# Looked-up features placed tile by tile in the block in front, in a recommendation tower

## What was changed

In the list, "place" is split in two: "bottom" (VectorE's copy of the bottom feature) stays at the start of the block, and "place" (ScalarE's copy of looked-up features) of the first three tiles of blocks 2 and 3 stands behind chunks of the block in front: behind chunk 1 of its third tile, chunk 3 of its third tile and chunk 1 of its fourth. The steps of the dense layers begin one chunk later. The pairs' load stands right behind the last stores of a block. The stores of a tile stand ahead of the loads of the bottom feature and of the parked features in SyncE's queue. The assumed length of a gather falls from 14 to 13, which puts turns earlier in the list.

```diff
-LENGTH = {"lookup": 38, ..., "turn": 5, "place": 0}
-GATHER_LENGTH = 14
+LENGTH = {"lookup": 38, ..., "turn": 5, "place": 0, "bottom": 0}
+GATHER_LENGTH = 13
...
+PLACED_AFTER = {("gram", b * BLOCK_TILES + q, j): (b + 1) * BLOCK_TILES + k
+                for b in range(1, BLOCKS - 1) for k, (q, j) in enumerate(((2, 1), (2, 3), (3, 1)))}
+PAIRS_CHUNKS = TILE_CHUNKS + 2
...
-            places[TILE_CHUNKS + 1 + i] = steps + places[TILE_CHUNKS + 1 + i]
+            places[PAIRS_CHUNKS + i] = steps + places[PAIRS_CHUNKS + i]
...
-        steps += [("place", first + q, 0) for q in range(BLOCK_TILES)]
+        steps += [("bottom", first + q, 0) for q in range(BLOCK_TILES)]
+        steps += [("place", first + q, 0) for q in range(BLOCK_TILES) if first + q not in PLACED_AFTER.values()]
...
             steps.append(chunk)
+            if chunk in PLACED_AFTER:
+                steps.append(("place", PLACED_AFTER[chunk], 0))
...
-PAIRS_AFTER = {("gram", (b + 1) * BLOCK_TILES, 1): b for b in range(BLOCKS - 1)}
+PAIRS_AFTER = {("gram", (b + 1) * BLOCK_TILES - 1, TILE_CHUNKS - 1): b for b in range(BLOCKS - 1)}
...
+                    if y == TILE_CHUNKS - 1:
+                        store_products(x)
                     if b < BLOCKS - 1 and (q, y) == (2, 3):
                         load_bottom(b + 1)
                     if PARKED_FROM - 1 <= b < BLOCKS - 1 and (q, y) == (0, 3):
                         load_looked(b + 1)
-                    if y == TILE_CHUNKS - 1:
-                        store_products(x)
...
-                elif kind == "place":
+                elif kind == "bottom":
                     fill_slot0(x)
```

More of the change, by code:

```diff
@@ L88, in groups_of @@
     return [min(GROUP, n - g) for g in range(0, n, GROUP)]
-LENGTH = {"lookup": 38, "gram": 16, "layer1": 27, "layer2": 52, "output": 15, "turn": 5, "place": 0}
-GATHER_LENGTH = 14
+LENGTH = {"lookup": 38, "gram": 16, "layer1": 27, "layer2": 52, "output": 15, "turn": 5, "place": 0, "bottom": 0}
+GATHER_LENGTH = 13
 GATHER_START = 60
 LOOKED_UP_IN = ((1, 2, 3), (), (), ())
+PLACED_AFTER = {("gram", b * BLOCK_TILES + q, j): (b + 1) * BLOCK_TILES + k
+                for b in range(1, BLOCKS - 1) for k, (q, j) in enumerate(((2, 1), (2, 3), (3, 1)))}
+PAIRS_CHUNKS = TILE_CHUNKS + 2
 def products_and_others():
```

## The computation

```python
e = jnp.stack([tbl_f[ids[:, f]] for f in range(26)], axis=1)     # (2048, 26, 128), written out in full there
all_emb = jnp.concatenate([r_bottom_output[:, None, :], e], axis=1)
gram = jnp.einsum('bfd,bgd->bfg', all_emb, all_emb)
z = gram[:, _TRIU_I, _TRIU_J]                                    # 351 pairs of 27 features
h = jnp.concatenate([z, r_bottom_output], axis=1)                # (2048, 479)
h = jnp.maximum(h @ W_top1 + b_top1, 0.0)                        # 512
h = jnp.maximum(h @ W_top2 + b_top2, 0.0)                        # 256
y = h @ W_top3
```

## Where the time went without the edit

| what | value |
|---|---|
| time, median of 3 (lowest to highest) | 413.88 us (412.3 to 414.49) |
| the profiled execution: its time, its span | 412.91 us, 411.1 us |
| TensorE products, busy | 371.1 us (90%) |
| VectorE, ScalarE busy | 245.7 us (60%) each |
| GpSimd busy | 269.2 us (65%) |
| mean granted TensorE clock | 0.975 |

### Its profile

One profiled execution on the slowest core, in us unless ns is written; L12 is line 12 of the kernel. 1 busy time (PEld: TensorE's weight loads), 2 busy tenths in 40 slices (PEclk: granted clock), 3 DMA queues, 4 the chain that ended last, 5 costly groups with the idle time before them and its releaser, 6 DMA issues.

```text
span 411.1 us, 6405 instructions
## 1 busy us (share of the span) xinstructions
PE 371.1 (90%) x2300; PEld 315.3 (77%) x2300; DVE 245.7 (60%) x398; ACT 245.7 (60%) x350; POOL 269.2 (65%) x266
## 2 busy tenths in 40 slices
PE   1999989999999999999896999758999488998986
PEld 1777768888888888888794888747879486877975
DVE  3899998998999999999324322224333015322442
ACT  4678899999999797987571324712333631325222
POOL 5788877777778777777777777773656777600020
PEclk9999999999999999999998999997999798999999
DMA  8789877778567467745498233496323562212110
GB/s 208 214 238 240 212 211 223 206 181 225 144 171 213 134 185 201 215 114 137 118 169 314 56 91 95 115 189 237 82 66 87 119 122 56 53 34 55 53 39 0
DMA packets 40650, 59.88 MB, mean 146 GB/s; under 512 B 15817, under 2 KB 27467, under 8 KB 40236
## 3 DMA queue, kind: packets, MB, share of 16 engines
q1 hardware_dynamic: 32136, 42.09, 38.1%
q0 software_dynamic: 8320, 16.87, 16.9%
q10 hardware_dynamic: 164, 0.52, 0.4%
HBM read 48.67 MB, written 10.79 MB: 145 GB/s over the span
## 4 chain that ended last, share of the span: by engine, by line
PE 77%; DMA 8%; ACT 6%; DVE 5%; SPq 2%; issue 2%; ACTq 0%; DVEq 0%
PE gram L543 21%; PE acc L516 17%; PE acc L517 16%; PE acc L548 6%; PE acc L549 5%; PE acc L550 5%; PE turned L528 5%; DMA pairs<-square 4%; DMA table_raw<-in_tbl 2%; ACT features L674 2%; PE acc L587 2%; SPq L376 1%; DVE pairs_lo L786 1%; ACT features L621 1%; DMA square<-products 1%
## 5 line engine op out<-in xcount | busy, mean ns | idle before, releaser
L492 POOL DMA_INDIRECT rows<-in_tbl,index x256 | 266.1, 1040 | 91.0 <-issue 76.0
L754 DVE TENSOR_SCALAR onehot<-wanted,row_number 125x513 fp32r<-125x513 int32 (+1 forms) x250 | 148.7, 667 | 1.2 <-PE acc L517 1.1
L516 PE MATMUL acc<-onehot,table_hi 125*128 125x512 f32 x320 | 130.7, 408 | 11.2 <-DVE onehot L754 9.1
L517 PE MATMUL acc<-onehot,table_lo 125*128 125x512 f32 x320 | 127.6, 399 | 0.0
L543 PE MATMUL gram<-features 128*108 128x104 f32 x1024 | 113.3, 266 | 10.9 <-ACT features L621 8.6
L543 PEld LDWEIGHTS gram<-features 128*108 128x108 f32 x1024 | 110.2, 182 | 15.8 <-ACT features L621 9.5
L516 PEld LDWEIGHTS acc<-onehot,table_hi 125*128 125x128 f32 x320 | 61.1, 191 | 26.9 <-issue 9.9
L609 DVE COPY products<-gram 107x832 f32<-107x832 f32 x32 | 32.7, 1023 | 72.9 <-PE gram L543 72.6
L517 PEld LDWEIGHTS acc<-onehot,table_lo 125*128 125x128 f32 x320 | 61.5, 192 | 12.8
L648 ACT ACTIVATE onehot<-distance,row_number 125x512 fp32r<-125x512 f32 x70 | 50.8, 726 | 15.1 <-PE acc L517 12.9
L609 ACT COPY products<-gram 107x832 f32<-107x832 f32 x32 | 27.4, 855 | 41.6 <-PE gram L543 41.6
(11 more groups left out here) (40 smaller groups left out, 271.6 us busy)
## 6 DMA issues: line engine op xcount, KB each, us to landing
table_raw<-in_tbl SPq DMA_DIRECT2D x19, 448.0 KB
wanted<-in_onehot_ids SPq DMA_DIRECT2D x30, 256.5 KB, 4.9
square<-products SPq DMA_DIRECT2D x64, 84.5 KB
parked<-staged SPq DMA_DIRECT2D x20, 256.0 KB, 3.3
looked<-parked SPq DMA_DIRECT2D x2, 2560.0 KB, 14.7
rows<-in_tbl,index POOLq DMA_INDIRECT x256, 4.1
wanted<-in_onehot_ids SPq DMA_DIRECT2D x10, 256.0 KB, 4.3
bottom<-in_xT SPq DMA_DIRECT2D x4, 256.0 KB, 4.3
```

The source lines that it names most:

```text
L492: pool.indirect_dma_start(out=rows[:, t % ROWS_RING, f, :], out_offset=None, in_=gathered[f], in_offset=bass.IndirectOffsetOnAxis(ap=index ...
L516: pe.matmul(to, table_hi[0:ROW_PARTS, v % HIGH_RING, c, :], of, start=(c == 0), stop=False)
L517: last = pe.matmul(to, table_lo[0:ROW_PARTS, v % LOW_RING, c, :], of, start=False, stop=(c == CHUNKS - 1))
L754: dve.tensor_scalar(onehot[0:ROW_PARTS, c, 0:columns(n)], ids_of(n, slice(0, ROW_PARTS)), row_number[0:ROW_PARTS, c:c + 1], None, ALU.is_e ...
```

## Forecast, written ahead of the run

Behind the lookups TensorE was taken to set the pace, idling between blocks. Gains of 3, 4 and 2 us make 9 off; 413.9 less 9 plus 3.5 given back is 408.5 us, between 404 and 413.

## Measured

The kernel now needs 2.8% less time.

| what | before | after |
|---|---|---|
| time, median of 4 (lowest to highest) | 413.74 us (412.3 to 414.49) | 402.56 us (400.14 to 407.25) |
| ratio to before | | 0.9718, 95% interval 0.9667 to 0.9768 |
| the profiled execution: its time, its span | 412.91 us, 411.1 us | 407.25 us, 405.4 us |
| TensorE products, busy | 371.1 us (90%) | 370.7 us (91%) |
| GpSimd busy | 269.2 us (65%) | 272.2 us (67%) |

The change makes the kernel 11.2 us faster.

What follows compares the result with a forecast made beforehand.

Steps and rivals of the forecast that it cites:

- the gain of the last block: At the last block's start: 4 us gained, like the third block's changeover, with the slower clock included.
- the 3.5 us given back: Losses set against the 9 us: 1 us for placements between copies of products, 2 to 3 us for earlier turns.
- The 2.25 and 5.88 us at the starts vanish, and part stays as a wait for pairs: Starts of blocks 2 and 3: waits vanish; in the earlier changeover about 5 us stay of 8.1, 3 us gained.
- The first changeover gains 2 us by its one chunk more: First changeover, where TensorE waited 3.30 us for pairs: one more chunk ahead of the layers gains 2 us.
- The six placements between copies of products cost 1 us: On ScalarE: six moved placements of 1.4 us now stand between copies of products, costing 1 us.
- Turns outrun the gathers at tiles 10 to 13: 2 to 3 us: Tiles 10 to 13 are turned just as rows land, GpSimd issuing only 17 gathers in 20 us: 2 to 3 us lost.
- Moving the pairs' issue changes nothing, the parked features' load behind it perhaps 0.8 us: The pairs' issue already waited for stores only; parked features' load behind it may bring their split from 278.6 to 277.8 us.

## Review

### Why the prediction was wrong, and what the change does

The prediction gave 408.5 us, a gain of 5.4; the kernel took 402.56 us, a gain of 11.2. Its mechanism held in the main: TensorE idles where one block ends and the next begins, and the way of the pairs (the products of features, stored to memory and loaded again for the dense layers) sets when the next dense layers can start. Two terms of its sum did not hold: the gain of the last block and the 3.5 us given back.

**The main cause** is the later start of the layers. Behind the last chunk of a block its products are stored, loaded again and split, and the first product with pairs comes 15 to 18 us behind the issue of those stores wherever TensorE is there in time. What shortens a changeover is work done in that stretch. The later start of the layers puts one more chunk of 1.6 us into it, in each of three changeovers. With that part alone undone the kernel took 409.27 us, 6.7 us longer, with 14.1 us of waits for pairs in place of 9.3. With the placements and the turns undone, so that the later layers and the new order of SyncE's queue (a tile's stores ahead of the loads for later blocks) were left, it took 404.71 us, 8.1 us under the kernel before on the same chip. By these medians it is the larger share of the gain. The later layers were not run without the new queue order; with that order alone undone, two of four executions were as fast as the changed kernel.

**The second cause** acts at the start of the last block alone. There a bunch of four placements (ScalarE's copies of looked-up features, 4.95 us) stood ahead of copies of turned rows that TensorE needed at once; it waited 5.88 us, and its next 64 products took 8.5 us. Moving the placements or moving the turns takes most of it away: either one left as it was before, alone, cost nothing that could be measured (403.13 and 401.6 us), with a wait of 2.2 us there, while with both left as before the wait was 5.86 us and the last block took 88.5 us against 81.0 to 84.6 us. What both together cost in time, some 3 us, is within the noise. The placements moved alone in the kernel before brought 4.5 us.

Point by point:

- "The 2.25 and 5.88 us at the starts vanish, and part stays as a wait for pairs": they did vanish. In the third block 4.80 us of wait for pairs stayed where the sum had about 5, and the block was 2.9 us shorter where it had 3. The placements are not what brought this: moved alone in the kernel before they turned 8.1 us of waits there into 7.4, and put back in the changed kernel they left the block no longer (55.0 for 55.8 us).
- "The first changeover gains 2 us by its one chunk more": 1.9 us in the profiled execution. Part of that agreement is luck. The wait of 3.30 us for pairs went whole, and a wait of 1.95 us with slower products behind it came, as splitting "place" puts the four placements of block 1 in a row. The sum had nothing for that.
- "The last block gains 4 us alike, slower clock included": this term was too small. It is 6.1 us in the profiled execution, of which 0.9 are turns done earlier, and 8 to 10 us in three of the experiments that kept the later layers (81.0 to 82.5 us for 90.7). The cleanest of these has the turns where they were, so that its last block holds the same work as before: 82.5 us, 8.2 less. There all waits of TensorE fall from 13.5 to 8.2 us and its products take 72.2 us in place of 75.4, at a granted clock of 1.00 in place of 0.94. The sum had taken the last block by analogy with the block in front. In the kernel before TensorE came late there, and so did the split of the pairs, behind a late copy of products on VectorE: the first product with pairs came 21.8 us behind the stores' issue, with five further waits in that changeover, of 0.66, 0.69, 1.45, 0.17 and 0.26 us. So more stood above the floor than in the block in front. In the profiled execution of the changed kernel waits of 1.01 and 4.52 us took their place.
- "The six placements between copies of products cost 1 us": no such cost. TensorE never waited for a copy of products in the changed kernel's second half.
- "Turns outrun the gathers at tiles 10 to 13: 2 to 3 us": the mechanism was named, and put in the wrong stretch. Behind 200 us TensorE waited for no row. In the lookups, which fill the first half of the kernel together with block 0, it did: 6.3 us in the profiled execution, and block 0 ended 5.2 us later. Of the three other traces with the same early turns two have such waits, of 6.1 and 7.3 us, and block 0 ends 5.9 and 6.3 us later in them; the third has none, and block 0 ends 1.4 us later. One of those with the waits still took only 403.59 us. With the turns put back the time was 401.6 us, so what the turns cost as a whole is not resolved from zero.
- "Moving the pairs' issue changes nothing, the parked features' load behind it perhaps 0.8 us": with the order of SyncE's queue put back alone the kernel took 404.82 us, too spread to tell. The transfer of pairs in the second changeover fell from 8.59 to 6.26 us, and with the old order put back it took 6.95.

So the first step that failed is the last block's gain of 4 us, which measured 6.1 to 9.7 us. The second is the give-back of 3.5 us: it was about nothing in the stretch that it was charged to. What the early turns cost stands in the lookups, for which the sum had nothing: there block 0 ended 1.4 to 6.3 us later.

The clock had fallen behind the longest waits: in the kernel before, the granted clock was 0.89 between 260 and 290 us, about the wait of 5.88 us, and the nine products with pairs behind it came 0.43 us apart where later ones come 0.23 us apart, the levels of 1.2 and 2.4 GHz. These nine cost 1.8 us beyond the wait. The Trainium skill, TensorE: Matmul & The Clock Gate, section "HAM oscillation — how this bites in real kernels", describes the same: waits on data let the clock fall again and again, and each costs more than the wait. The trace agrees. Behind waits of about 2 us the runs show both: 64 products took 8.14 us behind a wait of 1.95 us in the changed kernel, and 6.63 us behind one of 1.93 us in the kernel with SyncE's queue put back.

```profile
260.00:290.00 30.00, 21.87 (x162) 19.52 (x162) 9.97 (x19) 11.52 (x14) 18.55 (x20) 0.89 0.72 179
```

(The kernel before, one stretch: start and end; length; busy us and count of TensorE, its weight loads, VectorE, ScalarE, GpSimd; granted clock; DMA share; GB/s.) How the idle time is cut up may matter as well: with the placements put back, the second changeover had waits of 2.26 and 1.02 us in place of one of 4.80, and the clock granted between 262 and 292 us was 0.94 where the changed kernel's was 0.89. That may be one more reason why putting them back cost nothing; it is one pair of traces.

### What to carry to other kernels

Where results go through memory and come back, measure from the last producer to the first consumer, and count what work stands between; a stall taken away in front of that floor comes back at the floor. Where work arrives later than the floor, as in the last block here, it does not come back, so look at each such place by itself. Two edits that remove the same stall look worthless when each is undone alone, so undo them together before calling either one spare. A step split in two can move its neighbours, so compare the whole list before and after. When a list is reordered by an assumed rate, look for its waits in the part of the program where the real rate is lowest, not only where the change is aimed.

### What the runs showed of the hardware

The gathers hold their pace less well early on. GpSimd issued 12 to 13 in 20 us between 20 and 60 us of the kernel before, and 17 in 20 us from 180 to 260 us. That fits the two waits for rows at 44.6 and 58.9 us in the changed kernel; the other four stand between 120 and 150 us, where the kernel before issued 14 to 16 and the changed one 13 to 16. Two stretches of the kernel before (start and end; length; GpSimd busy us and count; granted clock; DMA share; GB/s):

```profile
20.00:40.00 20.00, 16.50 (x12) 1.00 0.91 242
40.00:60.00 20.00, 16.34 (x13) 1.00 0.82 194
```

The stores between blocks were late in two traces: the last ones of block 2 landed in 4.13 us in the changed kernel's chain of waits, those of block 1 in 2.20 us, with SyncE's four issues taking 3.27 us where others take 1.6. The same stood in the kernel with the layers five chunks in (issues of 3.63 us, 4.29 us to landing), and in no other. What delays them was not tried, and nothing on the change is concluded from it.

```profile
266.13 2.20 DMA square<-products
...
321.92 4.13 DMA square<-products
```

The Trainium skill, DMA: Bandwidth & Descriptors, section "Anatomy of one DMA — SWDGE (gpsimd) path", puts the fixed part of a transfer at about 2.0 us and most of that down to the receipt of the write. These stores go by the other path, from SyncE; the 2.1 to 2.8 us to landing of those between blocks in the other chains of waits are near it in size.
